# Two heads of a pair on separate row groups of TensorE in the second attention, masks of the first attention's maxima on VectorE, and waits of the experts' second product one by one

## The chip, the cores and the metric

One core of a Trainium2 chip runs the whole program, as one launch. The metric is the device time of that launch in microseconds (us), the median of several runs. The engines are called by the profile's names: PE is TensorE (its matmuls), PEld its weight loads (a weight load puts the stationary operand into the array), DVE is VectorE, ACT ScalarE, POOL GpSimd, SP SyncE, which here only issues DMAs.

## What is computed

The input is x, 32 batches of 512 tokens with 256 channels. Four stages follow one another, each added to its input:

```python
x = x + attn_a(ln(x))     # 16 heads of 16; a bucket of 64 queries sees its own bucket (causal) and the one before
x = x + ffn(ln(x))        # 8 experts, each token to its best 2, capacity 2048 tokens an expert
x = x + attn_b(ln(x))     # 16 heads of 16 over all 512 keys, scores + slope[h] * (k - q), full softmax
x = x + ffn(ln(x))
# attn_b: scores = einsum('bqhd,bkhd->bhqk', Q, K) * scale + slopes[h] * (k - q); softmax; @ V; @ Wo
# ffn:    inter = relu(tokens @ first[e]); out = inter @ second[e]; weighted, scattered back by index
```

attn_a ends in a feed-forward part of its own (256 to 1024 to 256, gelu).

## The kernel before

There are four phases: `phase_local` (attn_a and the first routing), `phase_experts`, `phase_alibi` (attn_b and the second routing) and `phase_experts` again. Every engine has its own instruction list; each list is written out by hand in one order, and semaphores tie the lists together.

**The two attention phases** are software pipelines over the 32 batches. A period works on several batches at once, in stages named by letters: F (normalize, transpose, project queries and keys), S (first maxima of the scores), A (scores, exponentials, product with the values), O (output projection) and C (routing). A period is cut into steps u (32 in `phase_alibi`, 40 + 9 in `phase_local`), and `MISC` is a hand-written table that says at which step each small job (a transposition, a projection, the router's logits) stands. Bank numbers and semaphore values are worked out by `Turns`: a job waits for `free[bank]` before it writes a PSUM bank and raises `full[bank]` after.

Softmax needs the maximum of each row before the exponential. Stage S computes the scores once with queries on the output's partitions, takes their row maxima on DVE (negated, in `nm`), and PE transposes those into `mT`, which a DMA lays as one more row under the query stack. Stage A then computes the scores again, transposed (keys on the partitions), with the maximum subtracted inside the matmul by that extra row, and ACT takes exp straight from PSUM. To keep float32 accuracy with one fast pass, queries and keys are cut in a high and a low part, and the three products high-high, high-low, low-high are stacked along the contraction: 3 x 16 = 48 rows a head (`stack_half`, L354).

In `phase_alibi` the stack of keys KS holds the two heads of a pair under each other, 96 rows, plus rows of the position bias. The stack of queries QS has one slot for each of the 16 heads, with zeros in the rows of the other head of its pair. So a score matmul contracts over 102 or 103 rows, of which a good half are zeros for this head. Step u of PE is: two score matmuls of stage A (L1654, banks 0 and 1, 512 columns each; each waits for its own bank, emptied by ACT's exp, L1441); on odd u the product with the values of the slot before (`products`, L1581, four heads side by side on 32 columns of the array each, two passes in float32); then the maxima's matmuls of this step (L1667, two or three, in three banks 2 to 4, each emptied by a DVE reduction, L1503); then the job of `MISC`. `max_jobs(u)` says how many of the 64 maxima stand at a step: three in two steps at the ends, 48 over the 21 steps between.

In `phase_local` the maxima (`maxima`, L851 to 862) take three matmuls a job, 1024 jobs in all: one with the identity that writes the mask (0 or -1e30) into both halves of a bank (L857, bfloat16, 384 columns), and one for each head of the pair that accumulates on it (L860, 192 columns). One DVE reduction (L724) takes both maxima. In the last nine steps of a period, the feed-forward part, each step holds a first product (L937), a second product (L870) and two jobs of maxima.

**The experts** (`phase_experts`) go over 32 chunks of 512 tokens each time the phase runs. PE's order in a chunk: the first product (L1213, 24 matmuls, into four banks h0 to h3), the transpositions of the next chunk's rows (L160, 8 matmuls), a wait until all four of the h banks have been emptied, and the second product (L1226, 48 matmuls, which read the cut copies of h in SBUF). ACT (L1113) and DVE (L1169) write the high and the low part of each h bank to SBUF, one bank after the other; DVE's write is what empties the bank.

`apart(engine, passed)` raises a semaphore that nobody waits for: it stands between two waits of an engine, so that they become two instructions in its list.

## Time and profile before

| | us |
|---|---|
| median of 3 runs | 6685.22 (6672.74 to 6697.23) |
| the profiled execution, its own time | 6668.44 |
| its span, first to last instruction | 6666.5 |
| PE busy | 6141.6 (92%) |
| DVE busy | 3655.0 (55%) |
| ACT busy | 2777.8 (42%) |
| POOL busy | 1645.9 (25%) |
| mean granted clock of PE | 0.962 |

The phases follow one another with little overlap: `phase_local` to about 3035 us, the first experts to 3503 us, `phase_alibi` to about 6215 us, the second experts to the end. The profiled execution is one run of the program; the differences that are worked out from it are set against its own time, 6668.44 us, which lies 16.8 us below the median of the runs. PE's busy share is taken from modelled ends, and a matmul whose bank is not yet free or whose weights are late is shown longer; starts are exact.

### The profile page before, as it was taken

What the parts mean: (1) busy time and instruction counts of PE and PEld (TensorE: products, weight loads), DVE (VectorE), ACT (ScalarE), POOL (GpSimd) and SP (SyncE); (2) the same over time, 40 slices, a digit from 0 to 9 for tenths busy, and PEclk for the clock granted to TensorE, in tenths of its full rate; (3) what the DMA queues carried; (4) which work ended last, traced back from release to release, by engine and by line L of the source; (5) the groups of instructions that cost most, each with busy time, mean ns of one, the idle gap of its engine ahead of it and who ended that gap; (6) DMA issues with size and microseconds to landing.
All of it is one profiled execution on the core that took longest, in us unless ns stands there. A gap on an engine that the chain in (4) does not pass through costs nothing. (4 is left out here: it accounts for less than half of the span.)

```text
span 6666.5 us, 114056 instructions
## 1 busy us (share of the span) xinstructions
PE 6141.6 (92%) x35584; PEld 3964.3 (59%) x35584; DVE 3655.0 (55%) x9499; ACT 2777.8 (42%) x5345; POOL 1645.9 (25%) x1492
## 2 busy tenths in 40 slices
PE   4999999999999999987985999999999999999698
PEld 2666666666666666656873555555555555554587
DVE  3444444444444444433445677777777777775344
ACT  1333334333333333332331555555555555555233
POOL 1122222222222222122441122222222222221344
PEclk7999999999999999988997999999999999999799
DMA  8544455444445544403665455555555444442354
GB/s 202 112 100 97 97 107 109 98 100 96 93 86 95 96 92 87 77 20 95 141 124 92 92 102 98 100 101 99 100 100 93 85 83 83 86 84 45 76 97 86
DMA packets 480213, 638.12 MB, mean 96 GB/s; under 512 B 59693, under 2 KB 301763, under 8 KB 479654
## 3 DMA queue, kind: packets, MB, share of 16 engines
q1 hardware_dynamic: 418048, 562.49, 42.5%
q0 software_dynamic: 61632, 68.47, 5.9%
q8 instruction: 341, 5.59, 0.4%
q14 instruction: 192, 1.57, 0.1%
HBM read 342.27 MB, written 320.34 MB: 99 GB/s over the span
## 5 line engine op out<-in xcount | busy, mean ns | idle before, releaser
L1503 DVE TENSOR_REDUCE b_nm<-b_bank 128x1 f32<-128x512 f32 x2048 | 1296.4, 684 | 463.5 <-PE b_bank L1667 442.6
L1441 ACT ACTIVATE b_pr<-b_bank 128x512 f32<-128x512 f32 x2048 | 1109.4, 595 | 708.8 <-PE b_bank L1654 695.1
L724 DVE TENSOR_REDUCE l_nm<-l_bank 128x2 f32<-128x384 f32 x1024 | 542.6, 552 | 965.8 <-PE l_bank L860 911.2
L1654 PE MATMUL b_bank<-b_QS,b_KS 103*128 103x512 f32 x2048 | 852.5, 481 | 34.3 <-issue 21.3
L1667 PE MATMUL b_bank<-b_KS,b_QS 102*128 102x512 f32 x2048 | 770.3, 448 | 77.3 <-DVE b_nm L1503 51.3
L635 ACT ACTIVATE l_pr<-l_bank 128x384 f32<-128x384 f32 (+2 forms) x1280 | 531.2, 424 | 637.5 <-PE l_bank L833 627.9
L1667 PEld LDWEIGHTS b_bank<-b_KS,b_QS 102*128 102x128 f32 x2048 | 365.4, 193 | 661.3 <-issue 443.5
L1581 PE MATMUL b_bank<-b_pr,b_VP 128*32 128x512 f32 x4096 | 569.0, 629 | 0.2 <-ACT b_oT L1429 0.2
L1654 PEld LDWEIGHTS b_bank<-b_QS,b_KS 103*128 103x128 f32 x2048 | 374.8, 195 | 256.2 <-ACT b_pr L1441 140.3
L833 PE MATMUL l_bank<-l_QS,l_KS 97*128 97x384 f32 (+2 forms) x1280 | 522.4, 415 | 0.0
L937 PE MATMUL l_bank<-l_nT,l_w 128*128 128x512 f32 x1024 | 492.4, 604 | 18.1 <-issue 10.7
L623 ACT ACTIVATE l_parts<-l_bank,l_bf 128x512 f32<-128x512 f32 x256 | 175.9, 687 | 760.7 <-PE l_bank L937 760.6
L860 PE MATMUL l_bank<-l_KS,l_QS 96*128 96x192 f32 x2048 | 491.8, 336 | 0.5 <-issue 0.5
L870 PE MATMUL l_bank<-l_w,l_parts 128*128 128x256 f32 x2048 | 479.2, 380 | 0.0
L870 PEld LDWEIGHTS l_bank<-l_w,l_parts 128*128 128x128 f32 x2048 | 390.0, 190 | 148.9 <-issue 107.7
L831 PE MATMUL l_bank<-l_mask_k,l_identb 128*128 128x384 bf16 (+2 forms) x1280 | 388.7, 304 | 48.5 <-issue 17.7
L1226 PE MATMUL e__bank<-e_w2p,e_h 128*128 128x256 f32 x3072 | 383.1, 284 | 49.3 <-DVE e_h L1169 49.3
L1226 PEld LDWEIGHTS e__bank<-e_w2p,e_h 128*128 128x128 f32 x3072 | 371.8, 191 | 62.9 <-issue 62.9
L860 PEld LDWEIGHTS l_bank<-l_KS,l_QS 96*128 96x128 f32 x2048 | 380.7, 200 | 24.4 <-issue 2.6
L857 PE MATMUL l_bank<-l_mask_q,l_identb 128*128 128x384 bf16 x1024 | 348.4, 340 | 43.8 <-DMA l_KS<-d_k_parts 21.1
L1213 PE MATMUL e__bank<-e_xT,e_w1p 128*128 128x512 f32 x1536 | 364.7, 394 | 12.5 <-DVE e_xT L1158 12.5
L281 POOL DMA_INDIRECT d_queue<-b_z,b_idx x256 | 253.2, 989 | 443.8 <-DVE b_idx L245 361.1
(230 smaller groups left out, 8881.3 us busy)
## 6 DMA issues: line engine op xcount, KB each, us to landing
l_QS<-d_q_parts SPq DMA_DIRECT2D x384, 128.0 KB, 7.7
l_KS<-d_k_parts SPq DMA_DIRECT2D x384, 128.0 KB, 8.0
b_QS<-d_q_parts SPq DMA_DIRECT2D x384, 128.0 KB, 7.0
b_KS<-d_k_parts SPq DMA_DIRECT2D x384, 128.0 KB, 7.5
e_x<-d_queue SPq DMA_DIRECT2D x64, 520.0 KB, 4.1
d_q_parts<-l_parts SPq DMA_DIRECT2D x64, 512.0 KB, 2.7
d_k_parts<-l_parts SPq DMA_DIRECT2D x64, 512.0 KB, 2.7
d_q_parts<-b_parts SPq DMA_DIRECT2D x64, 512.0 KB, 2.7
```

The lines of the kernel that those rows point to most:

```text
L635: A.activation(pr[0:nk, slot % 2, 2 * e:2 * e + 2, 0:nq], bank[e][0:nk, 0:2 * nq].rearrange("p (h q) -> p h q", h=2), ACT.Exp).then_inc(fr ...
L724: V.tensor_reduce(nm[:, t, 2 * hp:2 * hp + 2], bank[at][:, 0:2 * QW].rearrange("p (h k) -> p h k", h=2), AX.X, ALU.max, negate=True).then_ ...
L833: M.matmul(to, KS[p][0:STACK + 1, hp, kt * P:kt * P + nk], QS[p][0:STACK + 1, 2 * hp:2 * hp + 2, q0:q1], start=False, stop=True).then_inc( ...
L860: ins = M.matmul(bank[at][:, e * QW:(e + 1) * QW], QS[p][0:STACK, 2 * hp + e, t * P:(t + 1) * P], KS[p][0:STACK, hp, t * P:t * P + QW], st ...
L870: ins = M.matmul(bank[5 + q][:, t % 2 * C:(t % 2 + 1) * C], G[m % 4][:, t * P:(t + 1) * P], w2[:, m, :], start=m == 0 and t % 2 == 0, stop ...
L937: ins = M.matmul(to[:], w1[:, c, k * P:(k + 1) * P], nT[:, c, :], start=c == 0, stop=c == CT - 1)
L1226: ins = M.matmul(bank[k][:, t % 2 * C:(t % 2 + 1) * C], h[:, hp, m, t * P:(t + 1) * P], w2[at][:, wp, m, :], start=(m, hp, wp) == parts[0] ...
L1441: A.activation(pr[:, slot % 2, 2 * (u % 2) + s, :], bank[k][:], ACT.Exp).then_inc(free[k], 1)
L1503: V.tensor_reduce(nm[:, t, h:h + 1], bank[at][:], AX.X, ALU.max, negate=True).then_inc(free[at], 1)
L1581: ins = M.matmul(outputs[32 * s:32 * s + 32, :], VP[p][:, kt, HG * g + s, :], pr[:, slot % 2, s, :], start=kt == 0, stop=kt == TT - 1)
L1654: M.matmul(bank[k][:], KS[p][0:ROWS + 1, 2 * g + e, kt * P:(kt + 1) * P], QS[p][0:ROWS + 1, HG * g + 2 * e + s, :], start=True, stop=True) ...
L1667: M.matmul(bank[at][:], QS[1 - p][0:ROWS, h, t * P:(t + 1) * P], KS[1 - p][0:ROWS, h // 2, :], start=True, stop=True).then_inc(full[at], 1)
```

## The change

It has three parts. In `phase_alibi`, the two heads of a pair lie on separate halves of the partitions, rows 0 and up and rows 64 and up (`FIRST`), in the stack of keys and in that of queries: 48 rows of parts, then the bias, then the row of the maximum (52 or 53 rows a head). QS has 8 slots instead of 16, and no zeros, so that the memsets of QS and KS fall away; the bias constants come in eight DMAs of POOL's instead of four, and the row of the maxima in two DMAs instead of one. The two score matmuls of a step, and the two maxima of a pair, are issued one behind the other after the waits for both of their banks, each wait followed by `apart`. The maxima go pair by pair (32 a period, at most two a step) and stand ahead of the product with the values. In `phase_local` the mask's matmul falls away, and DVE adds the mask while it takes the maximum, in two `tensor_tensor_reduce` of 192 columns, which also write their sum back to the bank; the sign is turned in ACT's copy of the transposed maxima. In `phase_experts` the wait for each h bank stands ahead of its first use in the first output tile.

```diff
+def stack_pairs(sp, QS, KS, half, bounce, sem):
+    by_head = {k: v.rearrange("s (f a e d) n -> s f e d a n", f=2, e=2, d=HD) for k, v in bounce.items()}
+    for blk, (q, k) in enumerate(((0, 0), (0, 1), (1, 0))):
+        for e in range(2):
+            to = P // 2 * e + HD * blk
+            for dst, name, part in ((QS, "q", q), (KS, "k", k)):
+                sp.dma_start(dst[to:to + HD, 4 * half:4 * half + 4, :].bitcast(F32), by_head[name][part, half, e]).then_inc(sem, 16)
...
 # phase_local, DVE
                     dve.wait_ge(full[at], JS.turn(i + 1, ("s", k)))
-                    V.tensor_reduce(nm[:, t, 2 * hp:2 * hp + 2], bank[at][:, 0:2 * QW].rearrange("p (h k) -> p h k", h=2),
-                                    AX.X, ALU.max, negate=True).then_inc(free[at], 1)
+                    apart(dve, S["dve_passed"])
+                    for e in range(2):
+                        of_head = bank[at][:, e * QW:(e + 1) * QW]
+                        ins = V.tensor_tensor_reduce(of_head, of_head, mask_q[:], 1.0, -3e38, ALU.add, ALU.max,
+                                                     nm[:, t, 2 * hp + e:2 * hp + e + 1])
+                    ins.then_inc(free[at], 1)
 # phase_local, PE: maxima
-            M.matmul(bank[at][:, 0:2 * QW].rearrange("p (h k) -> p h k", h=2), identb[:],
-                     mask_q[:].unsqueeze(1).broadcast_to([P, 2, QW]), start=True, stop=False)
             for e in range(2):
                 ins = M.matmul(bank[at][:, e * QW:(e + 1) * QW], QS[p][0:STACK, 2 * hp + e, t * P:(t + 1) * P],
-                               KS[p][0:STACK, hp, t * P:t * P + QW], start=False, stop=e == 1)
+                               KS[p][0:STACK, hp, t * P:t * P + QW], start=True, stop=True)
 # phase_experts, PE
-            for m in range(IT):
-                pe.wait_ge(free[J.bank(("h", m))], J.drained(n, ("h", m)))
             for t in range(TT):
                 if t % 2 == 0:
                     pe.wait_ge(free[k], J.turn(n, ("o", t // 2)))
+                    apart(pe, S["pe_passed"])
                 for m, hp, wp in parts:
+                    if t == 0 and (hp, wp) == PASSES[0]:
+                        pe.wait_ge(free[J.bank(("h", m))], J.drained(n, ("h", m)))
 # phase_alibi
+    FIRST = (0, P // 2)
+    BIAS, ROWS = 3 * HD, 3 * HD + 4
-        first, last, jobs = 8, 3, NH * TT
+        first, last, jobs = 8, 3, NPAIR * TT
-            return 3 * busy // 2 + (jobs - 3 * (first + last) // 2) * min(max(0, v - first), rest) // rest
+            return 3 * busy // 4 + (jobs - 3 * (first + last) // 4) * min(max(0, v - first), rest) // rest
+    def of_parity(stack, e, rows):
+        return stack[FIRST[e]:FIRST[e] + rows]
 # phase_alibi, POOL and DVE, once: memsets of QS[p] and KS[p] removed
 # phase_alibi, PE
                     for s in range(2):
+                        pe.wait_ge(free[JA.bank(("st", 2 * u + s))], JA.turn(i, ("st", 2 * u + s)))
+                        apart(pe, S["pe_passed"])
+                    for s in range(2):
                         k = JA.bank(("st", 2 * u + s))
-                        pe.wait_ge(free[k], JA.turn(i, ("st", 2 * u + s)))
-                        M.matmul(bank[k][:], KS[p][0:ROWS + 1, 2 * g + e, kt * P:(kt + 1) * P],
-                                 QS[p][0:ROWS + 1, HG * g + 2 * e + s, :], start=True, stop=True).then_inc(full[k], 1)
+                        M.matmul(bank[k][:], of_parity(KS[p], s, ROWS + 1)[:, 2 * g + e, kt * P:(kt + 1) * P],
+                                 of_parity(QS[p], s, ROWS + 1)[:, 2 * g + e, :], start=True, stop=True).then_inc(full[k], 1)
+                for k in max_jobs(u) if "S" in on_now else ():
+                    hp, t = k // TT, k % TT
+                    if k % 16 == 0:
+                        pe.wait_ge(stacked[k // 16], 16 * HALF_DMAS * (i + 2))
+                    for s in range(2):
+                        pe.wait_ge(free[JS.bank(("s", 2 * k + s))], JS.turn(i + 1, ("s", 2 * k + s)))
+                        apart(pe, S["pe_passed"])
+                    for s in range(2):
+                        at = JS.bank(("s", 2 * k + s))
+                        M.matmul(bank[at][:], of_parity(QS[1 - p], s, ROWS)[:, hp, t * P:(t + 1) * P],
+                                 of_parity(KS[1 - p], s, ROWS)[:, hp, :], start=True, stop=True).then_inc(full[at], 1)
                 if u % 2 == 1:
...
-                for k in max_jobs(u) if "S" in on_now else ():
-                    at, h, t = JS.bank(("s", k)), k // TT, k % TT
-                    if k % 32 == 0:
-                        pe.wait_ge(stacked[k // 32], 16 * HALF_DMAS * (i + 2))
-                    pe.wait_ge(free[at], JS.turn(i + 1, ("s", k)))
-                    M.matmul(bank[at][:], QS[1 - p][0:ROWS, h, t * P:(t + 1) * P], KS[1 - p][0:ROWS, h // 2, :],
-                             start=True, stop=True).then_inc(full[at], 1)
```

## Rows read from the trace of the kernel before

**Rows 1.** The page: busy us, share of the span, instructions.

```profile
PE 6141.6 (92%) x35584; PEld 3964.3 (59%) x35584; DVE 3655.0 (55%) x9499; ACT 2777.8 (42%) x5345; POOL 1645.9 (25%) x1492
```

**Rows 2.** Windows: length, busy us, clock, DMA share; `phase_local`, then `phase_alibi`.

```profile
510.00:2840.00 2330.00, 2264.59 (x14803) 1522.00 (x14803) 1104.37 (x3368) 888.67 (x1791) 528.05 (x540) 1.00 0.49 95
3780.00:6033.00 2253.00, 2163.11 (x10689) 1168.60 (x10685) 1628.34 (x3835) 1202.13 (x2265) 496.18 (x476) 0.97 0.50 94
```

**Rows 3.** Timeline (start, us, engine, shapes, [idle before]): an expert chunk.

```profile
6345.62 0.69 DVE L1169 SCALAR_TENSOR_TENSOR e_h<-e__bank,e_h 128x512 fp32r<-128x512 f32 x1 [0.67 <-ACT e_h L1113]
...
6346.57 5.98 PE L1226 MATMUL e__bank<-e_w2p,e_h 128*128 128x256 f32 x48 [0.74 <-DVE e_h L1169]
```

**Rows 4.** Timeline of PE, feed-forward part of `phase_local`.

```profile
1700.42 0.33 PE L857 MATMUL l_bank<-l_mask_q,l_identb 128*128 128x384 bf16 x1
...
1701.17 1.90 PE L937 MATMUL l_bank<-l_nT,l_w 128*128 128x512 f32 x4
```

**Rows 5.** Waits of PE in `phase_local`: us in total, times, longest.

```profile
PE l_bank L831 <- ACT l_pr L635: 12.5, 52, 0.3
```

**Rows 6.** Groups of DVE: busy us, mean ns, idle before, releaser.

```profile
L724 DVE TENSOR_REDUCE l_nm<-l_bank 128x2 f32<-128x384 f32 x1024 | 542.6, 552 | 965.8 <-PE l_bank L860 911.2
...
L1539 DVE TENSOR_TENSOR b_on<-b_bank,b_sums 128x256 f32<-128x256 f32 x128 | 54.3, 424 | 4.4
```

**Rows 7.** Timeline of PE, `phase_alibi`: steps 0, 1, 30, 31.

```profile
4904.59 0.73 PE L1654 MATMUL b_bank<-b_QS,b_KS 103*128 103x512 f32 x2 [2.23 <-issue]
...
4905.77 1.28 PE L1654 MATMUL b_bank<-b_QS,b_KS 103*128 103x512 f32 x2 [0.21 <-ACT b_pr L1441]
4906.98 1.93 PE L1581 MATMUL b_bank<-b_pr,b_VP 128*32 128x512 f32 x8
...
4980.44 0.71 PE L1654 MATMUL b_bank<-b_QS,b_KS 103*128 103x512 f32 x2
...
4981.61 0.99 PE L1654 MATMUL b_bank<-b_QS,b_KS 103*128 103x512 f32 x2
```

**Rows 8.** Timeline, same period: steps 23 to 25.

```profile
4964.69 0.62 PE L1654 MATMUL b_bank<-b_QS,b_KS 103*128 103x512 f32 x2
4965.12 1.08 ACT L1441 ACTIVATE b_pr<-b_bank 128x512 f32<-128x512 f32 x2 [1.06 <-PE b_bank L1654]
...
4965.24 1.06 PE L1581 MATMUL b_bank<-b_pr,b_VP 128*32 128x512 f32 x8
...
4966.24 0.73 PE L1667 MATMUL b_bank<-b_KS,b_QS 102*128 102x512 f32 x2
4966.58 0.42 PEld L1654 LDWEIGHTS b_bank<-b_QS,b_KS 103*128 103x128 f32 x2
...
4966.80 0.62 PE L1654 MATMUL b_bank<-b_QS,b_KS 103*128 103x512 f32 x2
...
4967.23 2.27 ACT L1441 ACTIVATE b_pr<-b_bank 128x512 f32<-128x512 f32 x4 [1.03 <-PE b_bank L1654]
4967.26 0.76 PE L1667 MATMUL b_bank<-b_KS,b_QS 102*128 102x512 f32 x2
...
4967.88 0.19 PEld L1654 LDWEIGHTS b_bank<-b_QS,b_KS 103*128 103x128 f32 x1 [0.18 <-ACT b_pr L1441]
...
4968.37 0.19 PEld L1654 LDWEIGHTS b_bank<-b_QS,b_KS 103*128 103x128 f32 x1 [0.30 <-ACT b_pr L1441]
```

**Rows 9.** Timeline of PEld: a job behind five waits.

```profile
4131.65 0.19 PEld L1667 LDWEIGHTS b_bank<-b_KS,b_QS 102*128 102x128 f32 x1 [0.21 <-DVE b_nm L1503]
4132.42 0.42 PEld L160 LDWEIGHTS b_bank<-b_ident,b_on 128*128 128x128 f32 x4 [0.58 <-issue]
```

**Rows 10.** Group of PE: products with the values, `phase_alibi`.

```profile
L1581 PE MATMUL b_bank<-b_pr,b_VP 128*32 128x512 f32 x4096 | 569.0, 629 | 0.2 <-ACT b_oT L1429 0.2
```

**Rows 11.** Timeline of DVE at the start of `phase_alibi`.

```profile
3504.95 6.88 DVE L1478 MEMSET b_QS<- 128x8192 f32 x1 [14.63 <-issue]
```

**Rows 12.** Window of `phase_alibi` behind the router's logits.

```profile
4014.80:4025.00 10.20, 10.20 (x30) 4.18 (x29) 5.31 (x16) 4.80 (x11) 0.00 (x0) 0.51 0.19 63
```

More of the change, by code:

```diff
@@ L1251, in phase_alibi @@
     JM = Turns([(job, 6 + n % 2) for n, (_, job, _) in enumerate(MISC)])
-    JS = Turns([(("s", n), 2 + n % 3) for n in range(2 * UNITS)])
+    JS = Turns([(("s", n), 2 + n % 3) for n in range(NH * TT)])
     JA = Turns([(("st", n), n % 2) for n in range(2 * UNITS)])
@@ L1498, in period @@
                         dve.wait_ge(full[JM.bank(("mT", 0))], JM.turn(n - 1, ("mT", 0)))
-                    if k == 32 and "A" in on_now:
+                    if k == 16 and "A" in on_now:
                         dve.wait_ge(full[JM.bank(("mT", 1))], JM.turn(n, ("mT", 1)))
-                    at, h, t = JS.bank(("s", k)), k // TT, k % TT
-                    dve.wait_ge(full[at], JS.turn(i + 1, ("s", k)))
-                    V.tensor_reduce(nm[:, t, h:h + 1], bank[at][:], AX.X, ALU.max, negate=True).then_inc(free[at], 1)
+                    for e in range(2):
+                        at, to = JS.bank(("s", 2 * k + e)), column(k // TT, e)
+                        dve.wait_ge(full[at], JS.turn(i + 1, ("s", 2 * k + e)))
+                        V.tensor_reduce(nm[:, k % TT, to:to + 1], bank[at][:], AX.X, ALU.max, negate=True).then_inc(free[at], 1)
                 if "F" in on_now:
```

51 lines of the change are left out of this document (23 added, 28 removed).

## The prediction

> **What bounds the kernel now.** I read the page first: PE is busy 92% of the span, DVE 55%, ACT 42% [rows 1]. Then the windows by phase: in `phase_local` PE is busy 2264.6 of 2330 us at full clock, DVE 1104; in `phase_alibi` PE is busy 2163 of 2253 us, DVE 1628 (72%), ACT 1202 (53%) [rows 2]. So PE sets the end everywhere, but a busy PE in `phase_alibi` need not be a working one, since a matmul that waits for its bank is shown longer. The timelines then say, phase by phase, what PE waits for.
>
> **The experts' waits.** In a chunk the second product starts at 6346.57, after 0.74 us of idle time behind the transpositions, which DVE's emptying of h3 ends (6345.62 + 0.69 us) [rows 3]. The change lets the first tile start on h0 to h2. Their 9 matmuls take 9 x 5.98/48 = 1.12 us, longer than the 0.74 us gap, so h3 is there when its turn comes. Four waits instead of one, and the two added `apart`, run ahead of queued matmuls and cost nothing; without that cover an `apart` would cost the 0.15 us found below. Nothing else becomes late: the next first product needs xT, which ACT and DVE write right behind h3, 5 us before. 64 chunks x 0.74 = -47 us (-40 to -50).
>
> **The mask in `phase_local`.** Two jobs of maxima take 1701.17 - 1700.42 = 0.75 us of PE between two f32 products, 0.37 a job [rows 4]. A job is 384 + 2 x 192 = 768 columns. At half of the columns the array's part falls to 0.19; but each of the two matmuls now needs its own weight load behind a short matmul. The expert's pitch of 5.98/48 = 0.125 us [rows 3], one weight load and a short matmul, gives 0.25 a job at most. I take 0.23, so -0.14 x 1024 jobs = -143 us. Half of the jobs stand among the scores, where PE already waits for ACT now and then, 12.5 us in all [rows 5]; a faster PE arrives earlier at these waits, and I give back 15 us: -128 us (-60 to -165; the lower end if all of the gain among the scores is given back). DVE pays. The new instruction is in no row. Its nearest rows are one reduction of 384 columns, 552 ns, and a two-operand instruction of 256 columns from PSUM, 424 ns [rows 6]; two of 192 columns lie between 0.55 (no change) and 0.85 us, with `apart` 0.15 more. That is 0 to 14 us a period of 89 us, in which DVE is busy 42 (1104 of 2330 [rows 2]). PE's free banks cover it, as the reductions have 965.8 us of idle time before them [rows 6]; without that cover it would be up to 0.45 us a job. The copies with scale -1 cost what they cost now.
>
> **The score pairs in `phase_alibi`.** A period is 32 steps and about 80.6 us. Two score matmuls behind one another start 4967.26 - 4966.80 = 0.46 us ahead of what follows, so one is 0.23 [rows 8]. If both halves of the array run at once, a pair takes what one takes: 64 pairs x 0.23 = 15 us a period less. The row that speaks for it is the product with the values: 4096 matmuls of 629 ns each, 32 columns wide, lie in 569 us of busy time, so four ran at once [rows 10]. No row shows it for halves of the rows; the cost of a pair lies between 0.23 and 0.46, and I take 0.24. Little of these 15 us reaches the end:
>
> (a) Even steps without a long job, 13 of 32. They last 1.18 us (step 0), 1.17 (step 30), and 1.54 in the mean of the 13, from first score matmul to first score matmul [rows 7]. ACT already paces them: the weight loads of step 25 wait for ACT's first exp (0.18) and for its second (0.30 more) [rows 8]. Now bank 0 is refilled while bank 1 is still read; the change asks for both. The loop is then: weight load to the start of exp, 0.54 (4966.58 to 4967.23 is 0.65, less the 0.11 us that this load came early); second exp 0.48 later (two of 0.60 in 1.08); its 0.60; 0.06 to the weight load (4968.37 against 4968.31); 0.08 more for the wait that stands in an instruction of its own. That is 1.76 us, whatever PE has to do. I take 1.85, since some steps have a copy ahead of their exps: +0.31 x 13 = +4.0 us.
>
> (b) Odd steps, 16. The pair saves 0.23, and the wait for the second bank that stood here (4967.88 to 4968.37 is 0.49 where 0.23 is normal) has moved into (a), 0.2. The maxima save 0.26. On the other side, every wait with `apart` is an instruction: five of them and a weight load take 4132.42 - 4131.65 = 0.77 us, 0.15 each [rows 9]. Two stand between the scores and the maxima, 0.30, of which half of the steps hide most behind queued work: +0.12 in the mean. Going into the narrow shape costs 0.55 - 0.46 = 0.09 and out of it 0.56 - 0.46 = 0.10 [rows 8]; where a job of full height follows the product there is one change more, 11 of 16 steps: +0.07. Sum -0.50, and I take -0.38, since in steps in which DVE is late already the maxima save nothing: -6.1 us.
>
> The Trainium skill (TensorEngine Tiling (Array Packing), Key Properties) says that a change of tiling mode, not of tile alone, drains TensorE. The 0.09 and 0.10 us above agree. Were each change free, the sum would be 1.1 us a period lower.
>
> (c) Even steps with a long job, 3: -0.25 x 3 = -0.8. (d) Three steps hold two pairs of maxima. The second pair needs a bank of the first one's, so it waits for matmul and reduction, 1.3 us; 0.6 of it is not hidden: +1.9.
>
> Sum -1.0 us a period, x 32 = -32 us. Ends: -8 us a period, if the waits hide; +8, if pairs run in turn. The same counts of DMAs and bytes move; the row of the maxima in two DMAs has eight steps of time. DVE, 72% busy, still fits: 58 us of 80.
>
> **The start of `phase_alibi`.** DVE's memsets, 6.88 us for QS [rows 11] and about half for KS, stand ahead of the first statistics, but the constants' loads land some 5 us before those end: -5 us (-8 to 0).
>
> **The sum.** 6668.4 - 47 - 128 - 32 - 5 = 6456 us for an execution like the profiled one; the median of the runs lies 16.8 above it, so 6473 us.
>
> **The rivals.**
>
> 1. The pairs pay in full, because PE is 96% busy in `phase_alibi` [rows 2] and the exps fit into the gaps. For it: ACT is busy only 53%. Against it: the loop of (a), which is latency, not throughput. Without (a) and (d) the period falls by 6.9, up to 9 if the maxima's waits also hide: 6473 + 32 - 32 x 8 = 6249 us. Chance 0.15.
>
> 2. PE's clock. At the end of some periods PE is granted 0.51 for 10.2 us, the level of 1.2 GHz, and what it did before was the router's 16 matmuls of 8 columns [rows 12]. The change thins PE's work in steps 20 to 31, from two or three matmuls of 0.23 in a row to one pair, and lets it wait 0.7 us in each even step; the low level may then come earlier, in every period. At the low level a product with the values takes 1.93 us instead of 1.06 [rows 7, 8], which adds 0.87 to about every 4 us; 20 us of it cost 4 to 5 us a period: 6473 + 32 x 4.5 = 6617 us. Against it: the long jobs of steps 12 to 19. Chance 0.15.
>
> 3. Slower: the two halves run in turn. The place is every score pair, the price 0.22 us for each of the 64. It lengthens the loop of (a) too, 13 x 0.22 = 2.9, the odd steps by 16 x 0.44 = 7.0, the rest by 1.4: +11 us a period, 6473 + 32 x 11 = 6825 us. It decides from 6.6 of these 11 us on, because then the 212 us that the forecast gains are gone. Against it: the four products side by side [rows 10]; for it, that no row shows different rows of the array at work together. Chance 0.10.
>
> The Trainium skill (TensorE: Matmul & The Clock Gate, Measured speedup vs the span model) gives a pack of matmuls the length of one plus about 4 ns for each more, row packing included. That bears on rival 3 only: by it a pair would be 0.23 to 0.24 us, as the sum has it.
>
> **How the numbers follow.** The forecast has 0.60, with a range of its own from 6370 to 6570 (local -60 to -165, `phase_alibi` -4 to +2 a period). The range of 8 in 10 goes from 6300 to 6640: it leaves out most of rival 1 and all of rival 3. 0.3% of 6685 is 20 us, about what runs of this kernel can tell from no change. Faster: all but rival 3 and a loss in `phase_alibi` that eats the other parts, 0.87. Same 0.03, slower 0.10.
>
> **What would show each step.** Experts: the idle time ahead of L1226 (0.74) gone and the chunk at 12.3 instead of 13.1 us. Local: two jobs in 0.46 instead of 0.75 us, the feed-forward step 0.29 shorter, PE's waits for ACT longer, DVE busier by up to 14 us a period and no one waiting for it. `phase_alibi`: the starts of a pair's two matmuls within a few ns or a weight load (0.11) of one another; even steps at 1.76 to 1.9 us; PE's gaps ahead of L1654 ended by ACT; a period of 78 to 82 us. What would make the whole wrong: starts 0.23 apart (rival 3), even steps below 1.6 us (rival 1), a mean clock in `phase_alibi` under 0.93 (rival 2), or the period bound by DVE.

## The result, and the profile after

The changed kernel takes 6924 us (median of 4 runs, 6915 to 6941) against 6686 us of before on the same chip: 1.036 times as long, 95% interval 1.033 to 1.039. The forecast was 6473 us, range 6300 to 6640. The result lies above the range, on the side of the third rival, but for another reason.

The page of the changed kernel, to be read beside [rows 1]: the span, the busy times, PE's busy tenths and its granted clock in the 40 slices.

```profile
span 6939.0 us, 120231 instructions
PE 6028.8 (87%) x34560; PEld 3600.3 (52%) x34560; DVE 3848.0 (55%) x12569; ACT 2788.0 (40%) x5345; POOL 1636.4 (24%) x1494
...
PE   4999999999999999879678888888888888888699
...
PEclk7999999999999999989868888888888888887799
```

PE is busy 87% of the span instead of 92%, and from the 21st slice on, where `phase_alibi` runs, its tenths fall to 7 and 8 and those of the clock to 6 and 8. A window of `phase_alibi`, to be read beside the second one in [rows 2], says it in one line (length, busy us of PE, PEld, DVE, ACT, POOL, clock, DMA share, GB/s):

```profile
3700.00:6300.00 2600.00, 2177.18 (x10732) 926.21 (x10728) 1663.72 (x3845) 1219.08 (x2278) 495.02 (x476) 0.83 0.43 82
```

The clock is 0.83 where it was 0.97, and PE is busy 84% instead of 96%. No other engine took over as the bound: DVE is busy 64%, ACT 47%. What PE waits for in the same window (us in total, times, longest), first the changed kernel, then before in its own window:

```profile
PE b_bank L1676 <- ACT b_pr L1462: 208.5, 288, 1.3
PE b_bank L1687 <- DVE b_nm L1523: 191.8, 125, 2.5
```

```profile
PE b_bank L1667 <- DVE b_nm L1503: 42.2, 66, 0.9
...
PE b_bank L1654 <- ACT b_pr L1441: 1.7, 8, 0.2
```

Behind ACT and DVE on these banks PE now stands 400 us where it stood 44: one half ahead of the scores (L1676), for the exps, the other ahead of the maxima (L1687), for DVE.

**Where the 273 us between the two spans come from.** From the starts of the first and last matmuls of each phase (a chunk of the experts by its first products; their end is the last first product):

| part | before | after | difference | predicted |
|---|---|---|---|---|
| `phase_local`, a period | 88.4 | 86.1 | -2.2, in all -70 | -128 |
| experts, a chunk | 13.14 | 12.16 | -0.97, in all -61 | -47 |
| `phase_alibi`, first to last score | 2532 | 2915 | +383 | -32 |
| start of `phase_alibi` (experts' end to first score) | 143 | 164 | +20 | -5 |

Two parts brought 131 us, and the attention of `phase_alibi` lost 403: 20 ahead of the first score, 324 in the 27 full periods in the middle, and 59 in the first two and the last three, in most of which not all stages run.

**A period of `phase_alibi`** (first score matmul of a sample to that of the next, mean of the 27 in the middle) went from 80.65 to 92.65 us. The low level of the clock holds for 4.7 us of it before and 32.4 us after. Steps 20 and 21 of one period of the changed kernel (timeline: start, us, engine, what, [idle before]):

```profile
4516.84 0.50 PE L1676 MATMUL b_bank<-b_QS,b_KS 53*128 53x512 f32 x2
4516.94 0.19 PEld L1687 LDWEIGHTS b_bank<-b_KS,b_QS 52*128 52x128 f32 x2
...
4517.18 0.40 PE L1687 MATMUL b_bank<-b_KS,b_QS 52*128 52x512 f32 x2
...
4517.51 0.60 PE L1623 MATMUL b_bank<-b_ident,b_nm 128*8 128x128 f32 x4
...
4518.75 0.49 PE L1676 MATMUL b_bank<-b_QS,b_KS 53*128 53x512 f32 x2 [0.64 <-ACT b_pr L1462]
...
4519.18 0.51 PE L1687 MATMUL b_bank<-b_KS,b_QS 52*128 52x512 f32 x2
...
4519.53 1.39 DVE L138 BATCH_NORM_STATS2 b_stO<-b_res 128x6 f32<-128x256 f32 x4
...
4521.37 2.59 DVE L1523 TENSOR_REDUCE b_nm<-b_bank 128x1 f32<-128x512 f32 x4
...
4522.15 0.21 PEld L1687 LDWEIGHTS b_bank<-b_KS,b_QS 52*128 52x128 f32 x2 [2.78 <-issue]
4522.18 0.50 PE L1687 MATMUL b_bank<-b_KS,b_QS 52*128 52x512 f32 x2 [2.49 <-DVE b_nm L1523]
...
4522.60 1.94 PE L1601 MATMUL b_bank<-b_pr,b_VP 128*32 128x512 f32 x8
```

Step 21, from 4518.75 on, has two pairs of maxima. The first goes out at 4519.18; the second needs two of three banks, so one that the first pair has just filled, and DVE has statistics to do first: PE stands 2.49 us. Then the eight products take 1.94 us instead of 1.06 [rows 8]: the clock has gone to the 1.2 GHz level. The windows of 10 us before that point and of 13.5 us behind it (PE, PEld, DVE, ACT, POOL, clock):

```profile
4512.50:4522.50 10.00, 6.87 (x34) 2.73 (x32) 7.60 (x18) 4.28 (x8) 0.76 (x2) 1.00 0.29 106
4523.00:4536.50 13.50, 11.82 (x48) 3.81 (x40) 8.04 (x16) 5.99 (x11) 0.01 (x1) 0.51 1.07 146
```

Before the fall PE was busy 6.87 of 10 us, at full clock. In the 27 periods low stretches begin in step 9 (20 times), 15 (22), 21 (27) and 30 or 31 (27), and nearly nowhere else; ahead of the maxima of steps 9, 14 and 21 PE stands 1.68, 1.64 and 2.50 us in the mean.

### The profile page after: what moved, and what is told of

Read it like the earlier page. It is cut to its first block and busy times, and to the rows that moved or that the text cites. A ratio compares the mean times of both kernels' runs of the same rounds, so it can differ in the third digit from the quotient of the medians.

```text
span 6939.0 us, 120231 instructions
## 1 busy us (share of the span) xinstructions
PE 6028.8 (87%) x34560; PEld 3600.3 (52%) x34560; DVE 3848.0 (55%) x12569; ACT 2788.0 (40%) x5345; POOL 1636.4 (24%) x1494
## 5 line engine op out<-in xcount | busy, mean ns | idle before, releaser
L1523 DVE TENSOR_REDUCE b_nm<-b_bank 128x1 f32<-128x512 f32 x2048 | 1315.0, 683 | 581.7 <-PE b_bank L1687 557.4
L737 DVE CUSTOM_DVE_ANT_0 l_bank<-l_bank,l_mask_q 128x192 f32<-128x192 f32 x2048 | 680.9, 385 | 814.6 <-PE l_bank L872 742.2
L1676 PE MATMUL b_bank<-b_QS,b_KS 53*128 53x512 f32 x2048 | 599.6, 577 | 272.2 <-ACT b_pr L1462 252.1
L1687 PE MATMUL b_bank<-b_KS,b_QS 52*128 52x512 f32 x2048 | 536.1, 511 | 249.8 <-DVE b_nm L1523 227.5
L1601 PE MATMUL b_bank<-b_pr,b_VP 128*32 128x512 f32 x4096 | 720.6, 784 | 0.0
L1676 PEld LDWEIGHTS b_bank<-b_QS,b_KS 53*128 53x128 f32 x2048 | 231.9, 212 | 829.4 <-issue 828.5
L872 PE MATMUL l_bank<-l_KS,l_QS 96*128 96x192 f32 x2048 | 424.5, 310 | 46.5 <-DVE l_nm L737 24.3
L1687 PEld LDWEIGHTS b_bank<-b_KS,b_QS 52*128 52x128 f32 x2048 | 246.5, 222 | 383.2 <-issue 370.0
L872 PEld LDWEIGHTS l_bank<-l_KS,l_QS 96*128 96x128 f32 x2048 | 323.3, 196 | 147.6 <-issue 81.7
L1225 PEld LDWEIGHTS e__bank<-e_xT,e_w1p 128*128 128x128 f32 x1536 | 287.2, 190 | 70.6 <-issue 13.4
```

The lines of the kernel that those rows point to most:

```text
L737: ins = V.tensor_tensor_reduce(of_head, of_head, mask_q[:], 1.0, -3e38, ALU.add, ALU.max, nm[:, t, 2 * hp + e:2 * hp + e + 1])
L872: ins = M.matmul(bank[at][:, e * QW:(e + 1) * QW], QS[p][0:STACK, 2 * hp + e, t * P:(t + 1) * P], KS[p][0:STACK, hp, t * P:t * P + QW], st ...
L1225: ins = M.matmul(bank[k][:], w1[at][:, wp, c, m * P:(m + 1) * P], xT[:, xp, c, :], start=(c, wp, xp) == parts[0], stop=(c, wp, xp) == part ...
L1523: V.tensor_reduce(nm[:, k % TT, to:to + 1], bank[at][:], AX.X, ALU.max, negate=True).then_inc(free[at], 1)
L1601: ins = M.matmul(outputs[32 * s:32 * s + 32, :], VP[p][:, kt, HG * g + s, :], pr[:, slot % 2, s, :], start=kt == 0, stop=kt == TT - 1)
L1676: M.matmul(bank[k][:], of_parity(KS[p], s, ROWS + 1)[:, 2 * g + e, kt * P:(kt + 1) * P], of_parity(QS[p], s, ROWS + 1)[:, 2 * g + e, :], s ...
```

## The experiments

Times are medians; the ratio is to the kernel before on the same chip, with its 95% interval. Period, low clock and idle time of PE (ahead of scores / ahead of maxima) are us a period, read from each trace as above. Beside these runs the kernel before takes 6671 to 6686 us (medians), so a difference in us between two rows can be off by some 15; the ratios are free of that.

| run | us | ratio | period | low clock | idle |
|---|---|---|---|---|---|
| before | 6686 | 1 | 80.6 | 4.7 | 0.8 / 1.7 |
| changed kernel | 6924 | 1.036 (1.033 to 1.039) | 92.6 | 32.4 | 8.1 / 6.9 |
| two_parts | 6535 | 0.979 (0.977 to 0.981) | 80.6 | 4.7 | 0.7 / 1.8 |
| alibi_only | 7088 | 1.062 (1.059 to 1.065) | 93.7 | 35.1 | 8.0 / 7.0 |
| waits_per_bank | 6848 | 1.025 (1.023 to 1.028) | 90.8 | 34.4 | 2.5 / 5.9 |
| one_a_step | 6727 | 1.007 (1.005 to 1.010) | 87.0 | 25.4 | 8.1 / 3.4 |
| full_rows | 6860 | 1.027 (1.025 to 1.029) | 92.0 | 15.3 | 5.4 / 6.2 |
| maxima_last | 6975 | 1.044 (1.042 to 1.046) | 94.1 | 35.5 | 4.9 / 7.7 |
| ones_last | 6683 | 1.002 (1.000 to 1.003) | 84.4 | 15.3 | 5.4 / 5.8 |
| ones_last_bank | 6643 | 0.995 (0.993 to 0.996) | 84.7 | 19.6 | 1.6 / 3.4 |
| filler | 6797 | 1.017 (1.014 to 1.020) | 88.8 | 10.8 | 0.8 / 3.3 |
| three_score_banks | 6936 | 1.038 (1.034 to 1.041) | 92.6 | 33.6 | 3.0 / 10.4 |
| four_score_banks | 6965 | 1.042 (1.039 to 1.045) | 94.1 | 31.2 | 0.6 / 8.7 |
| full_three_banks | 6710 | 1.005 (1.003 to 1.006) | 86.9 | 7.9 | 1.0 / 6.4 |
| spread | 6850 | 1.025 (1.022 to 1.028) | 90.2 | 20.4 | 3.9 / 7.2 |
| spread_filler | 6769 | 1.013 (1.010 to 1.015) | 87.5 | 12.0 | 2.4 / 7.2 |
| ones_filler | 6676 | 1.000 (0.998 to 1.001) | 84.8 | 13.8 | 0.7 / 3.0 |
| ones_bank_filler | 6648 | 0.996 (0.994 to 0.998) | 84.3 | 20.2 | 1.0 / 2.7 |
| two_parts_again | 6532 | 0.979 (0.976 to 0.983) | 80.1 | 2.7 | 0.8 / 1.9 |

**1. Which part loses.** The kernel before with the hunks of `phase_local` and of the experts alone, and with those of `phase_alibi` alone:

> The kernel before with the experts' waits and the mask of phase_local alone. By the trace of the changed kernel phase_local's periods are 2.7 us shorter (x 30 = -80) and the experts' idle time of 0.74 us x 64 is gone (-47): 6685 - 127 = 6558 us (6540 to 6585). If so, the attention of phase_alibi costs 6924 - 6558 = +366 us. Rival: a good share of the loss is made outside phase_alibi (the start of the phases, DVE's longer maxima): then this kernel is at 6600 us or more.

> The kernel before with the new attention of phase_alibi alone (row groups, pairs, waits for both banks, maxima ahead of the products). If the parts add up: 6685 + 366 = 7051 us (7020 to 7080), phase_alibi as in the changed kernel: period 91 to 93 us, mean clock 0.83, even steps 1.76 us. Rival: the parts help or hurt one another, and the time is off the sum by 40 us or more.

The parts add up nearly, each a little beyond its range: the two win 137 us (139 in a second run, below), the attention alone loses 417, and together that is 280 where the changed kernel lost 238 by the medians and 273 by the profiled executions. A period of `phase_alibi` in alibi_only is 1 us longer than in the changed kernel, with 2.7 us more at the low clock; why was not looked into.

> The kernel before with the experts' waits and the mask of phase_local alone, once more beside the two runs above, so that they are compared on one chip: 6535 us (6520 to 6555), 0.979 of before.

**2. Which of its edits.** Two theories were put against one another: W, that PE's waits are what costs and what lowers the clock; H, that the thinner work on half of the rows lowers it whatever the waits are. The first edit gives each matmul of a pair its own wait (the same for the maxima):

```diff
-                    for s in range(2):
-                        pe.wait_ge(free[JA.bank(("st", 2 * u + s))], JA.turn(i, ("st", 2 * u + s)))
-                        apart(pe, S["pe_passed"])
                     for s in range(2):
                         k = JA.bank(("st", 2 * u + s))
+                        pe.wait_ge(free[k], JA.turn(i, ("st", 2 * u + s)))
                         M.matmul(bank[k][:], ...
```

> The changed kernel, but each of the two matmuls of a pair waits for its own bank only, right ahead of it, without the added instructions; row groups, halved stacks and order stay. Theory W: waiting for both banks makes PE idle (15.0 us of idle time a period ahead of scores and maxima, 2.5 before), and after such idle time the granted clock falls to the 1.2 GHz level (33 us a period). Then the idle time falls to under 8 us, the low stretches to under 15 us, even steps to 1.2 to 1.5 us, the period from 92 to 80 to 84 us: 6560 to 6680 us. Theory H: the thinner work of TensorE (53 rows, half the matmuls' time) lowers the clock whatever the waits are. Then the clock in phase_alibi stays at 0.83 to 0.87, the period at 87 to 91 us: 6800 to 6900 us.

The idle time ahead of the scores fell as W expects, from 8.1 to 2.5, and the short even steps to 1.2 to 1.6 us. But the sum of the odd steps rose from 57.5 to 60.8 us, the idle time ahead of the maxima stayed, and so did the low clock. The time and the period are in the ranges of H, and the clock is even lower than H said (0.81 in the window from 3700 to 6200 us). So the waits for both score banks are not what lowers the clock. The second edit takes the double pairs away:

```diff
-        return range(before(u), before(u + 1))
+        return range(u, u + 1)
```

> The changed kernel with exactly one pair of maxima in each of the 32 steps, so that no step has two. In the trace of the changed kernel PE is idle ahead of maxima for 1.64 us in step 14 and 2.50 in step 21 (both have two pairs), 0.87 in step 28, and the clock is low from step 15 and from step 21 on. Theory W: these idle times go, and the low stretches that begin behind them go too (3.4 and 10 to 17 us); the period falls from 92 to 85 to 87 us: 6700 to 6780 us. Theory H: the idle times go (3 to 4 us a period), the low stretches stay where they are: 6800 to 6850 us.

No other single edit to the changed kernel brings as much: 197 us (6924 to 6727; 192 by the ratios), as W has it. The low stretches from steps 15 and 21 are gone in every period; those from step 9 and from 30 stayed, and one from step 23 came, behind a wait of 0.46 to 1.01 us for DVE in steps 22 and 23. The third run keeps the waits and puts the work back: the stacks and full-height matmuls of before under the new schedule.

```diff
-                        M.matmul(bank[k][:], of_parity(KS[p], s, ROWS + 1)[:, 2 * g + e, kt * P:(kt + 1) * P],
-                                 of_parity(QS[p], s, ROWS + 1)[:, 2 * g + e, :], ...
+                        M.matmul(bank[k][:], KS[p][0:ROWS + 1, 2 * g + e, kt * P:(kt + 1) * P],
+                                 QS[p][0:ROWS + 1, HG * g + 2 * e + s, :], ...
```

> The changed kernel with the stacks and matmuls of before in phase_alibi (full height, one after the other, 0.46 us a pair), but with its waits for both banks, its pairs of maxima ahead of the products and its two steps with two pairs. Theory W (idle time of TensorE lowers the clock, whatever the height of the matmuls): even steps 2.0 us (1.76 + 0.23), idle time ahead of maxima as in the changed kernel, low stretches of 25 us a period or more, period 93 to 99 us: 6950 to 7150 us. Theory H (matmuls on 53 rows count as little work, and that lowers the clock): the clock in phase_alibi is back over 0.93, with low stretches under 12 us a period; the period is 85 to 89 us: 6700 to 6830 us.

Its window of `phase_alibi`, in the columns of the window above:

```profile
3700.00:6200.00 2500.00, 2183.91 (x10410) 1158.33 (x10410) 1613.20 (x3743) 1176.96 (x2202) 484.54 (x465) 0.92 0.44 82
```

The time lies between the ranges of the two theories, and neither holds alone. The schedule by itself, with the old matmuls, costs 11.3 us a period (92.0 against 80.6), as W says. But the clock is 0.92 instead of 0.83 and the low time half as long, at about the same idle time ahead of the maxima, as H says. Full height is not all that differs: in turn, the matmuls also keep PE at work for longer, and it stands 5.4 us ahead of the scores instead of 8.1. The pair on row groups, which takes less of PE, does not make the same schedule faster. A period in the middle is 0.7 us longer with it (92.65 against 91.95), some 20 of the 64 us between the two runs; the rest lies ahead of the first score and in the periods at both ends. With the price of the low clock from the next section, 0.3 us for each us of it, a full clock would give 82.9 us a period with pairs and 87.4 without: by this estimate the pairs save 4.5 us a period in this schedule, and the 17 us more at the low clock take back 5.1.

**3. What the low clock costs.** The changed kernel with matmuls that do no useful work in two kinds of waits:

```diff
                         pe.wait_ge(free[JA.bank(("st", 2 * u + s))], JA.turn(i, ("st", 2 * u + s)))
                         apart(pe, S["pe_passed"])
+                        if s == 0 and u % 2 == 1:
+                            idle_work(bank[JA.bank(("st", 2 * u))], 2)
...
                         apart(pe, S["pe_passed"])
+                        if s == 0 and k > max_jobs(u)[0]:
+                            idle_work(bank[JS.bank(("s", 2 * k))], 6)
```

> The changed kernel with matmuls that do no useful work in two of PE's waits: two of 512 columns in full height (0.21 us each) between the waits for the two score banks of an odd step, six between those for a second pair of maxima in a step. They write a bank that PE owns by then, and the real matmul overwrites it. If the low clock is PE's idle time made visible, the low stretches that begin in steps 15 and 21 go (3.4 and 11.6 us), and with them 3 to 4 us of the period of 92.65 us: 6924 - 32 x 3.5 = 6812 us (6780 to 6850). It prices the clock alone: no wait is taken away. Rival: the clock costs little, the waits themselves do: 6900 to 6960 us.

Its window:

```profile
3700.00:6200.00 2500.00, 2302.64 (x12171) 951.60 (x12169) 1661.64 (x3862) 1219.41 (x2281) 492.31 (x474) 0.94 0.45 85
```

127 us less, as expected, by adding 50 matmuls a period that compute nothing. No stretch begins in step 15 or 21 any more, and few in step 9 (5 instead of 20 of the 27 periods). The low time fell by 21.6 us and the period by 3.9, although the filling costs too: steps 14, 16 and 18 are 0.43 us longer and step 28 1.04, 2.3 in all. So a microsecond at the low level costs (3.9 + 2.3) / 21.6 = 0.29 us. The changed kernel's own trace gives about the same: steps 10, 11, 25, 26 and 27 stand in it at both levels, 10.6 us together at the high one and 15.6 at the low one, 0.32 for each us at the low level.

**4. The order.** The maxima behind the products again, with the double pairs and without:

> The changed kernel with the maxima behind the products with the values, as before; all else stays. Theory W: DVE has one product (1.06 us) more time, so the idle time ahead of maxima in step 9 (1.68 us) and before the first pair of the others goes; second pairs in one step still wait. Idle time ahead of maxima 6.9 to 3 to 5 us, low stretches 33 to 20 to 28 us a period, period 92 to 86 to 90: 6740 to 6860 us. Rival: the order costs nothing, as the product is due anyway: 6900 to 6940 us.

> One pair of maxima in each step and the maxima behind the products. Theory W: by the run with one pair a step the idle time ahead of maxima is 3.4 us, of which 1.75 in step 9 and 1.01 in step 22; both go with the order, and the low stretches behind them too; what stays is the one over the turn of the period (steps 31 to 2). Period 80 to 83 us: 6550 to 6650 us. Rival: the low stretches come from the steps' thin work and stay: 6680 to 6730 us.

> As the run with one pair a step and the maxima behind the products, with each matmul of a pair waiting for its own bank alone. Theory W: even steps from 1.76 to 1.2 to 1.5 us and the idle time ahead of scores from 8 to 2.5 us, so another 2 to 4 us a period less, low stretches under 10 us: period 76 to 80 us: 6420 to 6540 us. Rival: the run with waits per bank gave the shortened even steps back in the odd ones (sum of odd steps 60.7 against 57.5 us), since DVE paces: no more than 1 us a period less than the run without it: 6540 to 6620 us.

maxima_last missed: it is slower than the changed kernel. The wait in step 9 only moved in part to step 8 (1.68 became 0.72 and 1.13), other steps from 22 to 26 got waits of 0.4 us, and where the clock had gone low in step 21 or 22 it mostly stayed low to the period's end. With one pair a step the same order helps: low stretches begin in steps 29 and 30 alone, 15.3 us a period. The idle time of ones_last is no smaller than that of one_a_step (11.2 against 11.5 us) but lies in smaller pieces, and the clock falls less. All the same ones_last ends 33 us above its range, at the time of its rival, and the last of the three, 6643 us, 103 above its own. That one beats before by 0.5% but is 110 us behind two_parts, which it was expected to reach or beat.

**5. Other banks and another spread.** One more bank for the scores, or two, taken from the maxima and the other jobs; and as a control the same split under the old matmuls:

```diff
-    JS = Turns([(("s", n), 2 + n % 3) for n in range(NH * TT)])
-    JA = Turns([(("st", n), n % 2) for n in range(2 * UNITS)])
+    JS = Turns([(("s", n), 3 + n % 2) for n in range(NH * TT)])
+    JA = Turns([(("st", n), n % 3) for n in range(2 * UNITS)])
```

> One pair of maxima a step, three banks for the score pairs and two for the maxima (before two and three). A pair of scores then needs only the first exp of the step before, not the second: the even steps' loop of 1.76 us falls by one exp and its wait to 1.2 to 1.3 us, idle time ahead of scores from 8.1 to 2 to 3 us. Pairs of maxima now wait for the whole pair before, 1.28 us of DVE: idle time ahead of maxima from 3.4 to 4 to 7 us. Period 87.0 to 81 to 85 us: 6535 to 6665 us. Rival: DVE paces the short steps, all that the scores give up appears ahead of the maxima: 6700 to 6760 us.

> One pair of maxima a step, four banks for the scores, two for the maxima, one for all the other jobs of a step (two before). PE can be a whole step ahead of ACT: idle time ahead of scores under 1 us. Idle time ahead of maxima 4 to 7 us, and ahead of the other jobs up to 3 us, since each now waits until the one before is copied out. Period 79 to 84 us: 6470 to 6630 us. Rival: DVE and the single bank pace: 6680 us or more.

> The kernel before with the mask and the experts' waits, and in phase_alibi the full-height matmuls one after the other, but three banks for the scores and two for the maxima. The score matmul's wait for ACT in odd steps goes (0.2 to 0.3 x 16 = 4 us at most); the third of three maxima in a step waits for DVE, 0.65 x some 8 steps. Period 80.6 to 78 to 82 us: 6450 to 6580 us. It tells what the banks' split is worth without row groups.

All three missed: the two with pairs are slower than one_a_step by 209 and 238 us and far above their ranges, the second where its rival has it, the first 176 us beyond its rival, and the third is 130 us above its range. With pairs the idle time ahead of the scores fell as planned, from 8.1 to 3.0 and 0.6 us, and more than that came ahead of the maxima (3.4 to 10.4 and 8.7); in the run with four banks 8.4 us more came ahead of the other jobs, whose one bank must be emptied in between. With the old matmuls there was next to nothing to win ahead of the scores (0.7 in two_parts, 1.0 here), and the third maxima bank is worth 6.2 us a period (86.9 against 80.6). A pair takes two of these three banks at once, so it leaves less of that slack.

Then a spread by hand, waits per bank, with no maxima in seven short steps and a second pair at the end of seven long ones; and the same with matmuls without use in steps 29, 31 and 1:

```diff
+        late = {3, 13, 15, 16, 17, 18, 19}
+        count = [[0 if v in (6, 8, 10, 22, 24, 29, 30) else 1, int(v in late)] for v in range(UNITS)]
```

> The run with waits per bank, with the 32 pairs of maxima spread by hand: none in the short steps 6, 8, 10, 22, 24 and in 29 and 30, and a second one at the end of the long steps 3, 13 and 15 to 19, behind the 2 us job that gives DVE its time. If DVE's bursts are what the waits of PE come from, the idle time ahead of maxima falls from 5.9 us a period to 1 to 3, the low stretches from 34 to 10 to 20 us, and the period from 90.8 to 76 to 80 us, below the 80.6 of before: 6390 to 6520 us. Rival: DVE's and ACT's pace in the odd steps gives back what the even ones gain: period 81 to 84 us, 6540 to 6650 us.

> The same with two matmuls without use (0.21 us each) between the two score waits of steps 29, 31 and 1, where the last low stretch begins in every run with pairs (steps 29 to 2, 15 us a period, about 4 us of time). If they keep the clock at the 2.4 GHz level there: 2 to 4 us a period less than the run without them, 60 to 130 us in all. Rival: the narrow matmuls of the router in step 29 are enough to bring the clock down, whatever stands in the waits: the same time or up to 40 us more.

spread missed by 330 us, by an error of plan: a pair at the end of step 15 and one at the start of step 16 stand next to one another, which is a burst again (1.3 us of waiting in each of steps 14, 16, 18 and 20). It stands as one more case in which bursts bring waits. The fillers at the turn of the period worked as expected: 81 us less.

**6. Clock held, one pair a step.** As one_a_step and waits_per_bank with one pair, with fillers in the odd steps' score waits:

> The run with one pair a step, and two matmuls without use (0.21 us each) between the waits for the two score banks of each odd step, where PE stands 0.44 to 1.08 us. No wait is taken away. If the price of the low clock is 0.27 us for each us of it (by the steps that stand at both levels in the trace of the changed kernel), 15 to 20 us less of it give 4 to 5.4 us a period: 6727 - 32 x 4.7 = 6577 us (6540 to 6620). If the clock is then near 0.95 and the time still above that of the two other parts alone (6535), the pairs themselves bring nothing here. Rival: what is idle ahead of the maxima keeps the clock down: 6650 to 6730 us.

> One pair a step, waits per bank, and one such matmul in the odd steps between the two score waits (two in steps 1, 29 and 31). Even steps 1.2 to 1.5 us. If both gains add: 6577 less 2 us a period = 6510 us (6470 to 6560), below the two other parts alone. Rival: what the even steps give up comes back in the odd ones as in the first run with waits per bank: 6570 to 6640 us.

The low time fell by 11.6 us where 15 to 20 were expected, and the period by 2.2, since the fillers cost 1.2 themselves (0.43 in each of steps 16 and 18, 0.03 in the short ones); with them 3.4 / 11.6 = 0.29 us per us again. Step 9, where DVE is late by the router's ranks, keeps its wait of 1.74 us, and in 16 of 27 periods its low stretch (25 in one_a_step). The first ends at the time of before, in its rival's range, the second 0.4% below before and 8 us above its rival's. No version with pairs came near two_parts, which beats both kernels: 0.979 of before, 0.944 of the changed kernel (6535 / 6924).

## Why the prediction was wrong, step by step

**The experts.** Right in mechanism, short in size. The timeline of PE in a chunk after, to be read beside [rows 3]:

```profile
6664.72 1.03 PE L160 MATMUL e__bank<-e_ident,e_x 128*128 128x128 f32 x8
6665.51 6.00 PE L1239 MATMUL e__bank<-e_w2p,e_h 128*128 128x256 f32 x48
```

and of before the row of the transpositions, 1.77 us ahead of the product in [rows 3]:

```profile
6344.80 1.03 PE L160 MATMUL e__bank<-e_ident,e_x 128*128 128x128 f32 x8
```

From the transpositions to the second product it is 0.79 us now and was 1.77: 0.98 saved, not 0.74. The 0.74 is counted from the modelled end of the last transposition, but the next matmul may start 0.24 us ahead of that end. An idle time printed by the profile is a lower bound of what the wait costs when matmuls could have followed on.

**The mask in `phase_local`.** A job costs 0.20 us behind the scores' matmuls (0.23 was taken), but 0.31 behind the narrow products with the values, and in the feed-forward part two jobs take 0.61 us (median of 216) instead of 0.75, not 0.46. By these lengths a period would gain about 3 us, where the prediction had 4.5. It gains 2.2, because PE arrives early at other waits, as foreseen, but at one more of them than foreseen, and because the clock is low for 2.7 us a period where it was 0.9, which at the 0.3 us of section 3 is another 0.5. The waits of PE in `phase_local` after (total, times, longest):

```profile
PE l_bank L949 <- ACT l_mT L633: 20.1, 27, 0.8
PE l_bank L845 <- ACT l_pr L645: 18.7, 54, 1.2
...
PE l_bank L160 <- DVE l_y L782: 13.8, 13, 1.8
```

The first is new: before it was 0.8 us. The second was 12.5 [rows 5], the third 6.6. The -70 us lie inside the bounds of -60 to -165 that the text gave, near the end that was not believed in. The cost on DVE was of the size said, and not quite hidden: the new instruction takes 385 ns for 192 columns, and a job lasts 0.74 us on DVE from the start of its first to the end of the read-out behind its second, where it was 0.55. The third row above is a wait for DVE, 7 us longer than before.

**The pair.** This term of the sum was mis-sized, by what stands around the pair. The two matmuls of a pair start 3 to 4 ns apart in all but a few cases, so they run at once, and rival 3 fell: its mechanism is not what made the kernel slower. The pair's own length is the 0.24 us that the sum has, where nothing else is in the way: where the weights were loaded ahead and one more matmul of half height follows, that one starts 0.24 us behind the pair (medians of 53 cases in waits_per_bank, 188 in spread, 55 in ones_last_bank). Two things add to it in the changed kernel.

Where the weights of the pair are loaded only as it starts, the next starts 0.10 later: 0.34 us from a score pair to a pair of maxima (median of 513 at full clock), and loads follow one another by 0.11 us. Where the next has another shape, it starts 0.09 later: 0.33 from a pair of maxima whose weights were loaded ahead (4516.94, 4517.18 and 4517.51 above), also to matmuls of full height, to which a maximum of full height had 0.23. Where both hold it is 0.43 (as from 4522.18, with weights at 4522.15, to 4522.60 above). The prediction counted changes of shape for the narrow products alone, not between the half-height pair and the full-height jobs. Nor did it count weights that are not loaded ahead: at full clock those of 223 of 457 pairs of maxima with another shape behind them were loaded only at the start, in waits_per_bank those of none of the 273 that still start as a pair. Whether the added instructions or the longer waits hold these loads back was not tried.

What a pair saves in place can be read in steps 16 and 18, which hold two pairs and a long job and no wait: 2.59 us against 2.88 in full_rows. That is 0.15 a pair, some 9 us a period and not 15, and less where PE waits for ACT or DVE anyway. The Trainium skill (TensorE: Matmul & The Clock Gate, Measured speedup vs the span model) gives a pack the length of one and about 4 ns for each more. The trace agrees in the distance of the starts, and in the 0.24 us of the cases where nothing adds to it.

**(a) The even steps.** Right. The loop over ACT was put at 1.76 us and taken as 1.85. The shortest of many even steps is 1.76, and the eight short ones that stand at full clock (4, 6, 8, 10, 12, 20, 26, 30) last 1.81 in the mean, 1.53 before: +0.28, where +0.31 was said.

**(b) The odd steps.** Eight of them hold two maxima in both kernels and stand at full clock in both traces (3, 5, 7, 13, 15, 17, 19, 27). They are 0.10 us shorter in the mean, where 0.38 was said. Two pairs save 0.29 by steps 16 and 18, not 0.44 to 0.49; the 0.19 between that and 0.10 was not traced to its causes. Step 9 is 0.62 longer, since the maxima now come before the product, and DVE, late by the router's ranks, has that much less time.

**(c) The even steps with a long job.** Steps 16 and 18 are 0.28 and 0.52 us shorter at full clock, where 0.25 was said; the third, step 2, runs in part at the low level and is 1.0 longer (3.52 against 2.53).

**(d) The double steps.** The mechanism was named, the second pair needing a bank of the first one's; its price was not. 0.6 us each was said to be left uncovered. Steps 14 and 28 are 1.48 and 0.58 us longer at full clock. Step 21 is at the low level for a part in every period; in the one with the least of it (0.2 us) it is 2.22 longer. That is 4.3 in all where 1.9 was said (three times 0.6 is 1.8). The step of the prediction that failed here is the cover: it counted one matmul and one reduction, but not DVE's statistics that stand ahead of them in step 21, nor that the order of the maxima ahead of the products takes away what would have hidden the wait.

**The clock: the step that failed most.** The sum has no term for it; it left the low clock where it was. Rival 2 had the mechanism, with a chance of 0.15, and its sign, a mean clock under 0.93, came (0.83), but it mis-sized both factors: "20 us of it" at 0.22 us each, 4.5 us a period, 6617 us. It is 32.4 us at the low level, 27.7 more than before, at 0.29 to 0.32 us each; with 0.3 that is an estimated 8.3 of the 12.0 us by which the period grew. The rest, 3.7, is what the waits cost less what the pairs save. At a full clock throughout, the period would be 92.6 - 0.3 x 32.4 = 82.9 against 80.6 - 0.3 x 4.7 = 79.2; it grew by 3.7 where -1.0 was forecast, and the double steps (2.4 more than said) and the odd ones (up to 4.5) are more than enough for that. The same sum for one_a_step is 87.0 - 7.6 = 79.4: without the double steps and at full clock the pairs bring just nothing, where terms (a) to (c) said 2.9 less. What was left out is that the same thinning and waiting, which the sum counted as neutral, moves the clock. I had looked for the place behind the router, [rows 12], and that one is there (steps 29 to 2, 15 us in ones_last); the three places behind waits for DVE were not foreseen, because the waits themselves were not. The Trainium skill (TensorE: Matmul & The Clock Gate, A second HAM failure mode: psum-queue depth-cycling) tells of a kernel in which PE idles for short times between groups of matmuls as it goes round its PSUM banks, and the clock swings between the levels; this trace agrees (0.83 in `phase_alibi`, against 0.97).

**The start of `phase_alibi`.** The memsets went, but the first score comes 20 us later after the experts' end (164 against 143), in two_parts 144 and in alibi_only 162. Within this stretch the clock is at the low level for 94 of the 143 us before, and for 128 of the 164 after (99 in two_parts, 124 in alibi_only). At 0.3 us each the 34 us more are an estimated half of the 20; the other half is open.

What the runs do not settle: how waits and thin work divide the fall of the clock. one_a_step, which takes waits away and leaves the height, and full_rows, which puts full-height work back and leaves most of the waits, both shorten the low time (32.4 to 25.4 and to 15.3), and maxima_last and ones_last show that the sum of idle time does not decide it alone. And fillers that hold the clock without costing time were not found, so the gain of pairs at a held clock stands as a calculation.

## What to carry to other kernels

Where PE sets the end, an edit that makes its work thinner and lets it wait for other engines must be charged with the low level of the clock, here 0.3 us for each us of it. Look for the clock behind the waits: here low stretches began behind waits of 0.5 to 2.5 us for DVE, most of all where work is asked for in bursts (a pair takes two of three banks); the same work spread one by one was worth 197 us. And split a change that has several parts: its two plain parts were worth 2.1%, which the third hid.

## What was not expected of the hardware

Matmuls that compute nothing made the kernel 127 us faster (6924 to 6797), by bringing the clock of `phase_alibi` from 0.83 to 0.94. A schedule with full-height matmuls in turn was faster, not slower, than the same schedule with pairs side by side (6860 against 6924 us, of which some 20 us lie in the full periods), with half of the low time. Two matmuls on separate row groups start 3 to 4 ns apart and hold up what follows for 0.24 us; a weight load that is not hidden adds 0.10 to that, and a change between half and full height 0.09.
